# A merged attention stage with three small operands moved to PSUM and a new order of GpSimd's row sends and products

### What is the reference?

```python
ln1 = _layernorm(hidden_states, ln1_weight, ln1_bias)
qkv = jnp.einsum('sbh,oh->sbo', ln1, qkv_weight)
...
scores = jnp.einsum('qbhd,kbhd->bhqk', q, k) * scale
causal = jnp.tril(jnp.ones((S_, S_), bool))
scores = jnp.where(causal, scores, jnp.asarray(-1e+30, dtype))
attn = jax.nn.softmax(scores, axis=-1)
attn_out = jnp.einsum('bhqk,kbhd->qbhd', attn, v).reshape(S_, B_, H_)
proj_out = jnp.einsum('sbh,oh->sbo', attn_out, proj_weight)
hidden_after_attn = hidden_states + proj_out
ln2 = _layernorm(hidden_after_attn, ln2_weight, ln2_bias).reshape(-1, H_)
logits = ln2 @ router_weight.T
probs = jax.nn.softmax(logits, axis=-1)
top_p, top_i = jax.lax.top_k(probs, TOP_K)
...
pos = (jnp.cumsum(onehot, axis=0) * onehot).sum(-1) - 1
keep = pos < cap
buf = buf.at[exp_idx, pos_c].add(ln2[tok] * keep[:, None].astype(dtype))
h1 = jax.nn.gelu(jnp.einsum('ech,efh->ecf', buf, moe_w1))
h2 = jnp.einsum('ecf,ehf->ech', h1, moe_w2)
```

### What does the change do?

The score maximum `smax`, the sum of the router's exponentials `lsum` and the two top probabilities `pk` move from SBUF to PSUM, into a bank with `logits`, `placed` and `numbers`; `placed` and `largest` no longer share a place. TensorE's router step RT.s now waits for RB of the sequence before, where it waited for that sequence's LM. The step lists are new. 31 of the 36 query-key products are now D steps (21 before) and 5 are GpSimd's (15 before). GpSimd sends a sequence's rows in one run: those of sequence 4 come before V.6.6 and all of sequence 7's products, where they stood behind V.7.7, and only those of sequences 5 to 7 are left behind V.7.7. TENSOR_C, SCALAR_C and PAIRS, which are left out below, are rearranged to match.

```diff
@@ -348,11 +348,11 @@
             z1, zT1, zTa, zT2 = pb("z1", [P, GT, D]), pb("zT1", [P, GN]), pb("zTa", [P, GN]), pb("zT2", [P, GN])
             Q, qk, qd, av = pb("Q", [P, GN], 2), pb("qk", [P, GN], RQ), pb("qd", [P, GN], 2), pb("av", [P, GN], RV)
             score, attn = pb("score", [P, SEQ, GT * HEADS]), pb("attn", [P, SEQ, GT * HEADS], 2)
-            smax, ssum = pb("smax", [P, GT * HEADS]), pb("ssum", [P, GT * HEADS])
+            ssum = pb("ssum", [P, GT * HEADS])
             att, H = pb("att", [P, GT, D]), pb("H", [P, GT, D])
             mv = pb("mv", [P, GT, 2], 2)
             ve, rs, nm = pb("ve", [P, GT], 2), pb("rs", [P, GT], 2), pb("nm", [P, GT], 2)
-            lg, lmax, lsum, first_of = pb("lg", [P, GT, EXP]), pb("lmax", [P, GT]), pb("lsum", [P, GT]), pb("first_of", [P, GT])
+            lg, lmax, first_of = pb("lg", [P, GT, EXP]), pb("lmax", [P, GT]), pb("first_of", [P, GT])
 
 
             marked, earlier, run_on = [pb(n, [P, EXP, GT + 1]) for n in ("marked", "earlier", "run_on")]
@@ -361,7 +361,7 @@
             ones, chosen = wmf[:, SEQ * GN:SEQ * GN + P], wmf[:, SEQ * GN + P:SEQ * GN + 3 * P].rearrange("p (k t e) -> p k t e", k=2, e=EXP)
             st = [wmf[:, SEQ * GN + 3 * P + c * 6 * GT:SEQ * GN + 3 * P + (c + 1) * 6 * GT].rearrange("p (t k) -> p t k", k=6) for c in range(2)]
             over = wmf[:, SEQ * GN + P:SEQ * GN + 2 * P].rearrange("p (e t) -> p e t", t=GT)
-            rowf, pk, from_row = pb("rowf", [P, 2, TILES]), pb("pk", [P, 2, TILES]), sb("b_from_row", [P, TILES, 2], U32, ph)
+            rowf, from_row = pb("rowf", [P, 2, TILES]), sb("b_from_row", [P, TILES, 2], U32, ph)
 
             keep, gates = score[:, 0, :].rearrange("p (k t) -> p k t", k=2), score[:, 1, :].rearrange("p (t k) -> p t k", k=2)
             scale = float(HD) ** -0.5
@@ -383,39 +383,40 @@
             c_free = [sem(f"c_free{c}") for c in range(3)]
 
 
...
-            VECTOR_C = ("X.0 X.1 X.2 X.3 S.0.0 SM.0 SB.0 SS.0 X.4 AT.0 X.5 D.1.1 S.1.0 SM.1 HA.0 SB.1 XF.0 SS.1 D.2.0 AT.1 "
-                        "S.2.1 S.2.2 SM.2 X.6 LM.0 SB.2 RA.0 SS.2 RB.0 HA.1 AT.2 XF.1 D.3.2 S.3.0 S.3.1 S.3.3 SM.3 HA.2 SB.3 "
-                        "XF.2 LM.1 SS.3 RA.1 D.4.2 RB.1 D.4.3 AT.3 LM.2 D.4.4 RA.2 X.7 RB.2 S.4.0 S.4.1 SM.4 HA.3 SB.4 XF.3 "
-                        "D.5.0 D.5.1 D.5.2 D.5.3 D.5.4 D.5.5 SS.4 SM.5 SB.5 D.6.3 LM.3 D.6.4 AT.4 RA.3 D.6.5 D.6.6 RB.3 S.6.0 "
-                        "S.6.1 S.6.2 SS.5 SM.6 AT.5 SB.6 HA.4 D.7.3 XF.4 D.7.4 D.7.5 D.7.6 D.7.7 S.7.0 S.7.1 S.7.2 SS.6 SM.7 "
-                        "AT.6 SB.7 LM.4 HA.5 RA.4 XF.5 SS.7 RB.4 HA.6 AT.7 LM.5 XF.6 RA.5 HA.7 RB.5 LM.6 XF.7 RA.6 LM.7 RB.6 "
...
+            VECTOR_C = ("X.0 X.1 X.2 D.0.0 X.3 SM.0 SB.0 SS.0 X.4 D.1.0 AT.0 D.1.1 X.5 SM.1 SB.1 HA.0 SS.1 XF.0 AT.1 D.2.1 "
+                        "S.2.0 S.2.2 SM.2 SB.2 SS.2 LM.0 X.6 RA.0 HA.1 RB.0 AT.2 XF.1 D.3.1 D.3.2 D.3.3 S.3.0 SM.3 HA.2 LM.1 "
+                        "SB.3 XF.2 RA.1 D.4.0 RB.1 D.4.1 D.4.2 D.4.3 D.4.4 X.7 SS.3 SM.4 AT.3 LM.2 SB.4 RA.2 D.5.0 RB.2 D.5.1 "
+                        "D.5.2 D.5.3 D.5.4 D.5.5 SS.4 SM.5 AT.4 SB.5 HA.3 SS.5 XF.3 D.6.0 D.6.1 D.6.2 D.6.3 AT.5 D.6.6 S.6.4 "
+                        "S.6.5 SM.6 HA.4 LM.3 SB.6 RA.3 XF.4 SS.6 RB.3 HA.5 LM.4 XF.5 RA.4 D.7.0 RB.4 D.7.1 D.7.2 D.7.3 D.7.4 "
+                        "D.7.5 D.7.6 D.7.7 SM.7 SB.7 AT.6 SS.7 HA.6 XF.6 AT.7 LM.5 RA.5 HA.7 RB.5 XF.7 LM.6 RA.6 RB.6 LM.7 "
                         "RA.7 RB.7").split()
-            GPSIMD_C = ("R1.0 R1.1 R1.2 Q.0.0 R1.3 V.0.0 R1.4 Q.1.0 R2.0 V.1.0 V.1.1 Q.2.1 Q.2.2 R1.5 V.2.0 V.2.1 V.2.2 "
-                        "SC.0.0 Q.3.0 Q.3.1 R2.1 Q.3.3 SC.0.1 SC.0.2 SC.0.3 SC.0.4 R2.2 V.3.0 V.3.1 V.3.2 Q.4.0 Q.4.1 V.3.3 "
-                        "SC.0.5 SC.0.6 SC.0.7 R1.6 SC.1.0 SC.1.1 SC.1.2 SC.1.3 SC.1.4 SC.1.5 SC.1.6 SC.1.7 R1.7 SC.2.0 R2.3 "
-                        "SC.2.1 V.4.0 V.4.1 V.4.2 SC.2.2 V.4.3 Q.6.0 Q.6.1 Q.6.2 V.4.4 V.5.0 V.5.1 V.5.2 V.5.3 V.5.4 SC.2.3 "
-                        "V.5.5 SC.2.4 SC.2.5 SC.2.6 SC.2.7 SC.3.0 SC.3.1 SC.3.2 Q.7.0 Q.7.1 Q.7.2 R2.4 V.6.0 V.6.1 V.6.2 "
-                        "SC.3.3 V.6.3 V.6.4 V.6.5 V.6.6 SC.3.4 SC.3.5 SC.3.6 V.7.0 V.7.1 V.7.2 R2.5 V.7.3 V.7.4 V.7.5 V.7.6 "
-                        "V.7.7 SC.3.7 SC.4.0 SC.4.1 R2.6 SC.4.2 SC.4.3 SC.4.4 SC.4.5 SC.4.6 SC.4.7 R2.7 SC.5.0 SC.5.1 SC.5.2 "
-                        "SC.5.3 SC.5.4 SC.5.5 SC.5.6 SC.5.7 SC.6.0 SC.6.1 SC.6.2 SC.6.3 SC.6.4 SC.6.5 SC.6.6 SC.6.7 SC.7.0 "
-                        "SC.7.1 SC.7.2 SC.7.3 SC.7.4 SC.7.5 SC.7.6 SC.7.7").split()
-
...
+            GPSIMD_C = ("R1.0 R1.1 R1.2 R1.3 V.0.0 R1.4 V.1.0 V.1.1 R2.0 Q.2.0 Q.2.2 R1.5 V.2.0 V.2.1 V.2.2 Q.3.0 R2.1 SC.0.0 "
+                        "SC.0.1 SC.0.2 SC.0.3 SC.0.4 SC.0.5 SC.0.6 SC.0.7 R2.2 V.3.0 V.3.1 V.3.2 R1.6 V.3.3 SC.1.0 SC.1.1 "
+                        "SC.1.2 SC.1.3 SC.1.4 SC.1.5 SC.1.6 SC.1.7 R1.7 V.4.0 V.4.1 V.4.2 V.4.3 V.4.4 SC.2.0 SC.2.1 SC.2.2 "
+                        "SC.2.3 SC.2.4 SC.2.5 SC.2.6 SC.2.7 V.5.0 V.5.1 R2.3 V.5.2 V.5.3 V.5.4 V.5.5 Q.6.4 Q.6.5 R2.4 V.6.0 "
+                        "V.6.1 V.6.2 V.6.3 V.6.4 V.6.5 SC.3.0 SC.3.1 SC.3.2 SC.3.3 SC.3.4 SC.3.5 SC.3.6 SC.3.7 SC.4.0 SC.4.1 "
+                        "SC.4.2 SC.4.3 SC.4.4 SC.4.5 SC.4.6 SC.4.7 R2.5 V.6.6 V.7.0 V.7.1 V.7.2 V.7.3 V.7.4 V.7.5 V.7.6 V.7.7 "
+                        "R2.6 R2.7 SC.5.0 SC.5.1 SC.5.2 SC.5.3 SC.5.4 SC.5.5 SC.5.6 SC.5.7 SC.6.0 SC.6.1 SC.6.2 SC.6.3 SC.6.4 "
+                        "SC.6.5 SC.6.6 SC.6.7 SC.7.0 SC.7.1 SC.7.2 SC.7.3 SC.7.4 SC.7.5 SC.7.6 SC.7.7").split()
+
...
 
             def steps(names):
                 for x in names:
@@ -438,9 +439,12 @@
             K = wmf[:, 0:SEQ * GN].rearrange("p (s n) -> p s n", s=SEQ)
 
 
-            logits, shares_bank = PS[1][:, 2 * BANK:2 * BANK + P], PS[1][:, 3 * BANK:4 * BANK]
-            placed, hot = shares_bank[:, 0:P], shares_bank[:, P:3 * P].rearrange("p (k t e) -> p k t e", k=2, e=EXP)
-            largest, numbers = placed.rearrange("p (t e) -> p t e", e=EXP), shares_bank[:, 3 * P:3 * P + EXP]
+
+            small, shares_bank = PS[1][:, 2 * BANK:3 * BANK], PS[1][:, 3 * BANK:4 * BANK]
+            logits, placed, pk = small[:, 0:P], small[:, P:2 * P], small[:, 2 * P:3 * P].rearrange("p (k t) -> p k t", k=2)
+            numbers, lsum = small[:, 3 * P:3 * P + EXP], small[:, 3 * P + EXP:3 * P + EXP + GT]
+            largest, smax = shares_bank[:, 0:P].rearrange("p (t e) -> p t e", e=EXP), shares_bank[:, 3 * P:4 * P]
+            hot = shares_bank[:, P:3 * P].rearrange("p (k t e) -> p k t e", k=2, e=EXP)
             iota = const[:, CONST["iota"]][:, None, :].to_broadcast([P, GT, EXP])
 
             with nc.Block() as block:
@@ -622,7 +626,7 @@
                             else:
                                 last.then_inc(c_S, 1)
                         elif what == "SM":
-                            own(nc.vector.tensor_reduce(smax[:], over_keys(score, s), AX, ALU.max))
+                            own(nc.vector.tensor_reduce(smax, over_keys(score, s), AX, ALU.max))
                         elif what == "SB":
                             if s >= 2:
                                 v.wait_ge(c_V, count(GPSIMD_C, "V", s - 2))
@@ -662,8 +666,8 @@
                             v.sem_inc(c_LM, 1)
                         elif what == "RA":
                             v.wait_ge(c_LE, s + 1)
-                            own(nc.vector.tensor_reduce(lsum[:], lg[:], AX, ALU.add))
-                            own(nc.vector.reciprocal(lsum[:], lsum[:]))
+                            own(nc.vector.tensor_reduce(lsum, lg[:], AX, ALU.add))
+                            own(nc.vector.reciprocal(lsum, lsum))
                             own(nc.vector.tensor_tensor(lg[:], lg[:], per_tile(lsum), ALU.mult))
                             for c in range(2):
                                 top = pk[:, c, s * GT:(s + 1) * GT]
@@ -696,7 +700,7 @@
                             v.sem_inc(c_RB, 1)
 
                     own(nc.vector.tensor_scalar(keep, rowf[:], PAST, None, ALU.is_lt))
-                    own(nc.vector.tensor_tensor(gates.rearrange("p t k -> p k t"), pk[:], keep, ALU.mult))
+                    own(nc.vector.tensor_tensor(gates.rearrange("p t k -> p k t"), pk, keep, ALU.mult))
                     own(nc.vector.tensor_tensor(rowf[:], rowf[:], keep, ALU.mult))
                     own(nc.vector.tensor_copy(from_row[:].rearrange("p t k -> p k t"), rowf[:]))
                     v.sem_inc(c_last, 1)
@@ -739,7 +743,8 @@
                         elif what == "RT":
                             pe.wait_ge(c_ZT2, s + 1)
                             if s:
-                                pe.wait_ge(c_LM, s)
+
+                                pe.wait_ge(c_RB, s)
                             project(logits, zT2, w["router"], EXP, c_RT)
                         elif what == "PL":
```

(22 more changed lines are left out.)

### Where does the old version spend its time?

How to read it: one execution, slowest core, us unless ns; L and a number is a source line. 1 busy time by engine, 2 the same in 40 slices (tenths; PEclk the granted TensorE clock), 3 DMA queues, 4 the chain that set the end, 5 groups by cost and what they waited for, 6 DMA issues and landing times. The chain is left out here.

```text
span 2340.5 us, 26290 instructions
## 1 busy us (share of the span) xinstructions
PE 1751.4 (75%) x6264; PEld 963.2 (41%) x6264; DVE 1526.8 (65%) x1984; ACT 1158.2 (49%) x1467; POOL 1511.5 (65%) x978
## 2 busy tenths in 40 slices
PE   7956766518992473488888889879879878878888
PEld 7845544306871131134334334343343343333344
DVE  4657788721111558867978867877867877778720
ACT  1444422204431664267577567568468567555322
POOL 1235887770005298879789779779779777877710
PEclk9979887758995785599999999999999989989989
DMA  2500100114451266746566566566557565666400
GB/s 70 200 1 10 44 29 32 53 38 173 158 177 49 91 202 212 239 168 225 190 203 221 194 205 215 170 219 214 186 188 224 182 215 188 205 214 233 181 14 9
DMA packets 119088, 353.42 MB, mean 151 GB/s; under 512 B 17057, under 2 KB 33881, under 8 KB 118688
## 3 DMA queue, kind: packets, MB, share of 16 engines
q1 hardware_dynamic: 110752, 336.02, 42.5%
q0 software_dynamic: 8192, 15.89, 2.2%
HBM read 309.63 MB, written 43.12 MB: 151 GB/s over the span
## 5 line engine op out<-in xcount | busy, mean ns | idle before, releaser
L1580 POOL TENSOR_TENSOR m_h<-m_h,m_Cs 128x1024 f32<-128x1024 f32 x256 | 606.1, 2373 | 184.4 <-POOLq L1579 163.3
L1355 DVE TENSOR_TENSOR_SCAN m_h<-m_dA,ps 128x1024 f32<-128x1024 f32 x256 | 585.2, 2286 | 101.8 <-DVEq L1352 81.0
L1640 PE MATMUL ps<-m_h,const 128*128 128x512 f32 x512 | 270.3, 659 | 101.7 <-PEq L1638 101.7
L1343 DVE TENSOR_TENSOR ps<-m_Bs,ps 128x1024 f32<-128x1024 f32 x256 | 313.6, 1225 | 47.3 <-DVEq L1339 40.1
L1192 ACT ACTIVATE m_dA<-m_delta,m_rate 128x1024 f32<-128x1024 f32 x256 | 282.0, 1141 | 57.0 <-ACTq L1189 53.5
L1586 POOL TENSOR_TENSOR m_h<-m_h 128x1024 f32<-128x1024 f32 x128 | 302.6, 2364 | 10.0
L1537 POOL DMA_INDIRECT m_got<-slot_outs,m_slots x128 | 123.9, 968 | 230.4 <-POOLq L1535 189.8
L1720 PE MATMUL ps<-m_hb,wmf 128*128 128x512 f32 x448 | 224.5, 654 | 44.9 <-PEq L1627 40.8
L1720 PE MATMUL ps<-m_ha,wmf 128*128 128x512 f32 x448 | 199.3, 595 | 12.3 <-PEq L1627 9.4
L1640 PEld LDWEIGHTS ps<-m_h,const 128*128 128x128 f32 x512 | 103.9, 210 | 251.0 <-issue 250.9
L1203 ACT ACT_TABLE_LOAD x96 | 123.2, 1283 | 159.6 <-ACTq L1202 158.7
(11 more groups left out here) (237 smaller groups left out, 2926.5 us busy)
## 6 DMA issues: line engine op xcount, KB each, us to landing
m_Bs<-bc_rows SPq DMA_DIRECT2D x256, 512.0 KB, 4.9
m_Cs<-bc_rows SPq DMA_DIRECT2D x256, 512.0 KB, 4.1
slot_rows<-a_zeros SPq DMA_DIRECT2D x20, 512.0 KB, 7.5
e_xe<-slot_rows SPq DMA_DIRECT2D x16, 640.0 KB, 3.8
slot_outs<-e_ye SPq DMA_DIRECT2D x32, 320.0 KB, 2.2
a_x<-x_dram SPq DMA_DIRECT2D x8, 512.0 KB, 4.8
x_res<-X SPq DMA_DIRECT2D x8, 512.0 KB, 2.7
e_we<-moe_dram SPq DMA_DIRECT2D x16, 256.0 KB, 2.7
```

The lines of the kernel that those rows point to most:

```text
L1343: product = nc.vector.tensor_tensor(dBx, Bs[u % RB][:], dxp, ALU.mult)
L1355: nc.vector.tensor_tensor_scan(h[u % 4][:], dA[u % RA][:], dBx, 0.0, ALU.mult, ALU.add)._wait_ge(v_product, 1).then_inc(v_scan, 1)
L1580: product = nc.gpsimd.tensor_tensor(h[u % 4][:], h[u % 4][:], Cs[u % RB][:], ALU.mult)
L1640: mm = nc.tensor.matmul(acc[:, col[c]], ident, h[u % 4][:, col[c]], start=False, stop=n == NS - 1)
```

### How long did it take before?

| | before |
|---|---|
| median of 3 runs | 2334.15 us (2333.06 to 2339.89) |
| profiled execution, its time | 2342.34 us |
| its span | 2340.5 us |
| PE, DVE, ACT, POOL busy | 75%, 65%, 49%, 65% of the span |
| DVE busy from 350 to 400 us | 44.18 us of 50 |
| POOL busy from 460 to 524 us | 48.08 us of 64 |
| granted TensorE clock from 460 to 524 us | 0.50 |
| score subtraction L629, 128x768 and 128x1024 | 6567 ns and 1226 ns |
| GpSimd's query-key product L485 | 2361 ns |

### What was predicted before the run?

VectorE and GpSimd were taken to bound the merged stage. The terms -9, -15.5 and +6 gave about -18.5 us, counted as 15 because sequence 7's products wait behind sequence 4's sends: 2319 us, range 2307 to 2332.

### Did it help?

About level: a run takes 0.33% more time than it did.

The kernel became slower. Beside runs of the kernel before it took 2344.72 us (median of 5, 2342.88 to 2347.01) against 2333.46 us, a ratio of 1.0033 with a 95% interval of 1.002 to 1.0047. On another chip the same two kernels took 2345.31 us (12 runs) and 2339.95 us (18 runs), a ratio of 1.0023 (1.0012 to 1.0033).

What follows compares the result with a forecast made beforehand.

Steps and rivals of the forecast that it cites:

- The operands in PSUM make VectorE's operations short: VectorE in the merged stage: with the small operand in PSUM, short times save 18 us plus about 5.5, some 23 us.
- Ten products more cost VectorE 14 us: VectorE in the merged stage: ten more products at 1.22 us each plus handshakes add some 14 us of work.
- its last placement comes 9 us earlier: End of VectorE's work in the merged stage: its last step, placing the last sequence's rows, comes some 9 us earlier.
- Sequence 7's products wait behind sequence 4's sends: GpSimd: sequence 7's products wait for sends VectorE must first place, so about 18.5 us of gain is counted as 15.
- a backlog of 15.5 us of sends vanishes: GpSimd behind the last placement: of 36 us of sends only 20.3 are needed, so up to 15.5 us can vanish.
- The router's wait for the placement costs 6 us: TensorE's last two router steps must follow the placement before each: some 6 us of new waiting for VectorE.
- The later stages are unchanged: Stages behind the merged stage: they stay the same, so the merged stage's gain is the whole kernel's gain.
- The strongest way to a slower time: Merged stage: no short times, 14 us more on VectorE, late sequence 7 products, about 2344 us; chance of slower 0.08.

### Why was the prediction wrong?

The forecast was 2319 us, 15 us faster; the kernel became 5 to 11 us slower. The main cause: the new step lists cost the merged stage 19.2 us (last send at 506.9 us with the operands alone in PSUM and the old lists, at 526.1 us in the change, 527.75 us in a second execution of it), more than the operands gain in the old lists, 15.4 us (522.25 to 506.9 us). The lists put ten more products and the router of sequence 4 ahead of sequence 7's softmax on VectorE, and on GpSimd 32 sends ahead of sequence 6's last product with the values and all of sequence 7's. So sequence 7's products ended 13.7 us later, sequence 5's placement waited for them, and GpSimd stood idle for 16.08 us with 48 sends still to make. Moving sequence 5's steps forward, with all products left on VectorE, took 9.0 us off the stage. How the other 10 us divide between the ten further products and the order was not separated: eight of the products put on VectorE in the old lists moved the last send by 10.7 us, but about half of that was a wait that came from the place where three of them stood.

- *The operands in PSUM make VectorE's operations short, some 23 us of its time.* Right in mechanism and size: 804 ns became 296, 889 became 287, the subtraction over 896 elements 1.09 us in place of 6.10. With the operands alone the kernel took 2322.72 us, ratio 0.993. The agreeing statement in the Trainium skill ("SBUF — State Buffer", section "Who interferes with whom") is that a VectorE instruction with two SBUF inputs contends with a GpSimd instruction that reads SBUF, and one with at most one SBUF input, outside certain modes, does not. But the gain was counted in full on top of a new order that had mostly removed its cause: with the new lists and the operands in SBUF the operation of 804 ns took 578 and the subtraction 1.09 us, and the operands, with the router's new wait, moved the last send only from 528.3 to 526.1 us.
- *Ten products more cost VectorE 14 us, and its last placement comes 9 us earlier (3 us with the router's wait).* The step that failed. It came 10.2 us later (497.05 against 486.83 us). With the operands alone it had come 10.3 us earlier (476.55), so the new lists put it back by 20.5 us. The ten products' own time was counted; the order was not. The router of sequence 4, some 10.6 us, and two steps of sequence 5, some 5 us, now stand ahead of sequence 7's softmax, which starts at 419.38 us (406.91 before, 395.40 with the operands alone). Then VectorE waited 9.00 us for sequence 6's last product with the values, which stood behind 32 sends. These shares are read from the trace; no run moved the router by itself. A balance of busy times tells when the last step ends only while no engine waits.
- *Sequence 7's products wait behind sequence 4's sends.* Seen, but taken at 3.5 us of the whole sum. The products ended 13.7 us later (443.59 against 429.94 us).
- *Sequence 4's sends go ahead of sequence 7's products, so a backlog of 15.5 us of sends vanishes.* This failed too: from the start of the last placement to that of the last send it took 29.1 us, 6.4 us less than before (35.4); with the operands alone and the sends in their old order it already took 30.3. A send taken out of the backlog pays only if GpSimd has another to make in its place. It stood idle for 16.08 us ahead of a norm step, because sequence 5's rows had no places until 464.72 us: their norm step had waited behind the 32 sends, and their transposition on TensorE behind sequence 7's products. With these steps moved forward the last send came 9.0 us earlier.
- *The router's wait for the placement costs 6 us.* Right in size in the change: VectorE's idle time ahead of the router's maximum is 8.4 us in all, where it was 1.9. It is not what decided: with the operands alone and the old lists it was 12.3 us, and that kernel is the faster one.
- *The later stages are unchanged, so the stage's gain is the kernel's.* Right as far as is known: a first expert load 6.5 us later went with a kernel 6.5 us slower (3 to 10), while profiles with the new lists took a few us more behind the stage than most with the old ones, for which no cause is known. But executions of one kernel spread by 15 us, and the range of 2307 to 2332 us allowed only for the chance of the sum.
- *The strongest way to a slower time (2344 us): the short times don't appear, VectorE carries 14 us more, sequence 7's products start late behind the sends.* That the time was met is partly luck: the short times did appear; the late products were the part that came true.

### What carries over to other kernels?

When each engine walks a fixed list, a shorter backlog at the end is a gain only if the steps that feed it come early enough: follow one item of the backlog back through every engine's list, and look for a short step that stands behind a long run of others. Two changes that remove the same wait don't add up, so a sum over a diff needs each part priced in the order that the other part leaves. And a part of a merged change that stands alone, here three operands moved to PSUM, is worth timing alone: it was 13 us faster than the kernel before, where the whole was slower.

### What did the runs show of the hardware?

How long VectorE's operation with two SBUF inputs waits beside GpSimd's products differed. The two long subtractions waited for a whole run of products, not only for the one under way; an operation over 128 elements did not. Timeline of the kernel before:

```profile
325.75 6.96 POOL L485 TENSOR_TENSOR b_qk<-b_Q,wmf 128x1024 f32<-128x1024 f32 x3
328.88 6.57 DVE L629 TENSOR_TENSOR b_attn<-b_score,b_smax 128x768 f32<-128x768 f32 x1
332.67 1.96 POOL L492 TENSOR_TENSOR b_av<-b_attn,b_V 128x1024 f32<-128x1024 f32 x1
...
369.83 6.94 POOL L485 TENSOR_TENSOR b_qk<-b_Q,wmf 128x1024 f32<-128x1024 f32 x3
371.64 6.10 DVE L629 TENSOR_TENSOR b_attn<-b_score,b_smax 128x896 f32<-128x896 f32 x1 [0.34 <-DVEq L575]
...
418.99 7.93 POOL L492 TENSOR_TENSOR b_av<-b_attn,b_V 128x1024 f32<-128x1024 f32 x4
419.47 1.64 DVE L671 TENSOR_TENSOR ps<-b_lg,b_pk 128x128 f32<-128x128 f32 x1
```

The second subtraction starts inside a run of three products that ends at 376.77 us and itself ends at 377.74, 0.97 us after it; the first starts inside a run of four that ends at 334.63 and ends at 335.45. L671, started in the first of four products, ends at 421.11 us, 0.16 us after that product and while the other three still run. What makes the difference is not shown. Inside a send the same kind of operation kept its short time: L671 took 0.30 us at 469.19 us, in a send from 468.52 to 469.49 us of the kernel before.

The start of the merged stage also differs between executions of the same steps. The change and the two runs with sequence 5's steps moved forward have the same lists up to there, and their first sends start at 237.8, 236.3 and 240.4 us; the mean granted TensorE clock from 170 to 200 us, between its levels of 1.2 and 2.4 GHz, was 0.87, 0.95 and 0.82 of full speed.
